# Low parts of w1 and w3 moved from GpSimd to VectorE; low parts of the mix weights and shared chunks cut into pieces and placed elsewhere

### What does this kernel compute?

```python
def layer0(x):
    x = x + LN(attention(LN(x)))          # 32 heads of 8, 8 kv heads, causal
    h = silu(LN(x) @ W1.T) * (LN(x) @ W3.T)
    return x + LN(fwht(h) @ W2.T)         # 1024 hidden
def layer1(x):
    y = LN(x); ys = shifted_by_one(y)
    k = (y*tmk + ys*(1-tmk)) @ Wk.T + bk  # v alike
    r = silu(y*tmr + ys*(1-tmr)) @ Wr.T + br
    wkv = running_weighted_mean(k, v)     # a recurrence over the 512 tokens
    x = x + LN((wkv * r) @ Wo.T + bo)
    return x + LN(experts(LN(x)) + sigmoid(LN(x) @ seg) * shared(LN(x)))  # 32 experts, top 4; shared of 704
```

### What was edited?

The low parts of w1 and w3 are made by VectorE in eight pieces of 128x512, in attention's slot 16 (`NG`), and not by GpSimd. The cast and subtraction of the four mix weights are cut from one instruction each into eight, and begin after the rows of batch 1 are ready. A chunk's low part is three pieces instead of one. The chunks' low parts are at other places of GpSimd's program, and the high parts at other places of ScalarE's. The counts waited for follow.

```diff
@@ gpsimd, attention slot
-                if after in (3, 4):
-                    raw, hi, lo = ((w1raw, w1hi, w1lo), (w3raw, w3hi, w3lo))[after - 3]
-                    pool.wait_ge(w13_hi, after - 2)
-                    for k in range(DC):
-                        pool.tensor_tensor(lo[:, k, :], raw[:, k, :], hi[:, k, :].bitcast(F32),
-                                           ALU.subtract).then_inc(w13_lo, 1)
@@ gpsimd, after attention
             pool.wait_ge(pv_done, NG)
-            pool.tensor_copy(rwhi[:, :, :, :], rwraw[:, :, :, :]).then_inc(rw_hi, 1)
-            pool.wait_ge(rw_hi, 1)
-            pool.tensor_tensor(rwlo[:, :, :, :], rwraw[:, :, :, :], rwhi[:, :, :, :].bitcast(F32),
-                               ALU.subtract).then_inc(rw_lo, 1)
+            pool.wait_ge(rows_ready, 2 * TPB)
+            for w in range(4):
+                for k in range(DC):
+                    pool.tensor_copy(rwhi[:, w, k, :], rwraw[:, w, k, :]).then_inc(rw_hi, 1)
+            for w in range(4):
+                for k in range(DC):
+                    pool.wait_ge(rw_hi, DC * w + k + 1)
+                    pool.tensor_tensor(rwlo[:, w, k, :], rwraw[:, w, k, :],
+                                       rwhi[:, w, k, :].bitcast(F32), ALU.subtract)\
+                        .then_inc(rw_lo, 1)
@@ gpsimd, chunk_low
-                pool.tensor_tensor(chunk(c, 1), sraw[:, c % 2, :], chunk(c, 0).bitcast(F32),
-                                   ALU.subtract).then_inc(m_lo_ready, 1)
+                for part in range(3):
+                    f = slice(part * D, (part + 1) * D)
+                    pool.tensor_tensor(chunk(c, 1)[:, f], sraw[:, c % 2, f],
+                                       chunk(c, 0)[:, f].bitcast(F32),
+                                       ALU.subtract).then_inc(m_lo_ready, 1)
@@ gpsimd, order of the program
                 mix_low(0, q)
+            pool.wait_ge(h_lo_done, B * HC)
+            chunk_low(0)
+            chunk_low(1)
             power(8)
+            chunk_low(2)
             power(9)
-            chunk_low(0)
+            pool.wait_ge(rows_ready, 4 * TPB)
             wkv_low(pool, 0, 0)
+            chunk_low(3)
             mix_low(1, 0)
             mix_low(1, 1)
             wkv_low(pool, 0, 1)
             mix_low(1, 2)
-            chunk_low(1)
             power(10)
-            chunk_low(2)
             power(11)
-            for c in range(3, SHARED):
-                chunk_low(c)
+            chunk_low(4)
+            chunk_low(5)
@@ vector
+            def weights_low(w):
+
+                raw, hi, lo = ((w1raw, w1hi, w1lo), (w3raw, w3hi, w3lo))[w]
+                dve.wait_ge(w13_hi, w + 1)
+                for k in range(DC):
+                    for c in (slice(0, HID // 2), slice(HID // 2, HID)):
+                        dve.tensor_tensor(lo[:, k, c], raw[:, k, c], hi[:, k, c].bitcast(F32),
+                                          ALU.subtract).then_inc(w13_lo, 1)
                 if n == NG:
+                    weights_low(0)
+                    weights_low(1)
                     split_low(0, 0)
@@ scalar, order of the program
-            chunk_high(0)
-            chunk_high(1)
+            for c in range(4):
+                chunk_high(c)
             wkv_high(0, 0)
+            chunk_high(4)
             columns(1)
...
             exponents(1)
-            chunk_high(2)
+            chunk_high(5)
             apply_rows(0, 0)
-            chunk_high(3)
             split_high(3, 0)
             wkv_high(1, 0)
             copy_logits(0)
             shift(1, 1)
-            chunk_high(4)
             wkv_high(1, 1)
...
             shared_unit(0)
-            chunk_high(5)
             shared_unit(1)
@@ tensor
-            pe.wait_ge(w13_lo, 2 * DC)
+            pe.wait_ge(w13_lo, 4 * DC)
```

More of the change, by code:

```diff
@@ L619, in load_chunk @@
                 if c >= 2:
-                    sp.wait_ge(m_lo_ready, c - 1)
+                    sp.wait_ge(m_lo_ready, 3 * (c - 1))
                 else:
@@ L1837, in chunk_high @@
                 if c == 0:
-                    act.wait_ge(rw_lo, 1)
+                    act.wait_ge(rw_lo, 4 * DC)
                 else:
@@ L2296, in keys @@
             def keys(b):
-                pe.wait_ge(rw_lo, 1)
+                pe.wait_ge(rw_lo, 4 * DC)
                 pe.wait_ge(xt_ready, 2 * b + 2)
@@ L2372, in shared_up @@
                 if b == 0:
-                    pe.wait_ge(m_lo_ready, c + 1)
+                    pe.wait_ge(m_lo_ready, 3 * (c + 1))
                 for w in range(2):
```

### What does the profiler show before the change?

The page is one execution under the profiler, slowest core; times in us unless marked ns, Lnnn a source line. Parts: engine busy times, 40 slices in busy tenths (PEclk is TensorE's granted clock), DMA queues, the critical chain, the costliest instruction groups (busy, mean ns, idle before and its releaser), DMA issues.

```text
span 543.0 us, 9973 instructions
## 1 busy us (share of the span) xinstructions
PE 442.8 (82%) x3396; PEld 303.9 (56%) x3396; DVE 350.6 (65%) x853; ACT 270.9 (50%) x534; POOL 234.1 (43%) x312
## 2 busy tenths in 40 slices
PE   7987999999977698797984194597979899999754
PEld 3764455555433387676873172366768666666443
DVE  5966687887751548646468869895663455555336
ACT  7645767776686342323751460524352456556402
POOL 7874453444648304301400463127547055555600
PEclk9977999999998879897998577597989999999958
DMA  8445231111600289000000101599713355444182
GB/s 223 122 108 153 72 78 35 46 47 35 193 7 2 77 251 308 0 1 1 1 1 0 30 1 58 148 239 265 236 52 111 84 136 139 130 130 121 63 312 80
DMA packets 51674, 55.63 MB, mean 102 GB/s; under 512 B 10080, under 2 KB 42729, under 8 KB 51624
## 3 DMA queue, kind: packets, MB, share of 16 engines
q1 hardware_dynamic: 47176, 46.26, 31.5%
q0 software_dynamic: 4448, 8.73, 4.7%
HBM read 35.22 MB, written 21.73 MB: 105 GB/s over the span
## 4 chain that ended last, share of the span: by engine, by line
PE 48%; DVE 23%; issue 7%; ACT 6%; SPq 6%; DMA 6%; POOL 3%; DVEq 0%; ACTq 0%; POOLq 0%
PE ps L2426 7%; PE ps L2192 5%; PE ps L2142 5%; PE ps L2180 4%; PE ps L2451 4%; PE ps L2121 4%; PE ps L2181 3%; PE ps L2182 3%; PE ps L2407 3%; DVE st L1016 3%; PE ps L2100 2%; SPq L551 2%; PE ps L2154 2%; DVE h_lo L1184 2%; DMA max_parts_scratch<-m_cols 2%
## 5 line engine op out<-in xcount | busy, mean ns | idle before, releaser
L1747 ACT ACTIVATE probs<-ps 128x512 f32<-128x512 f32 x160 | 87.2, 598 | 41.0 <-PE ps L2121 40.0
L1117 DVE TENSOR_REDUCE negm<-ps 128x2 f32<-128x1024 f32 (+1 forms) x64 | 67.5, 1082 | 16.2 <-PE ps L2110 16.1
L884 POOL DMA_INDIRECT y_slots_scratch<-yblk,ids x48 | 47.2, 984 | 48.7 <-issue 28.1
L699 POOL TENSOR_TENSOR rstd<-ve,halfneg 128x4 f32<-128x4 f32 x15 | 15.6, 1041 | 118.9 <-DVE ve L1035 52.2
L2142 PE MATMUL ps<-probs,v_all 128*32 128x128 f32 (+3 forms) x512 | 50.5, 473 | 4.8 <-DVE att L1145 3.4
L2121 PE MATMUL ps<-q_ring,k_all 64*128 64x512 f32 (+3 forms) x256 | 41.0, 377 | 11.4 <-ACT probs L1747 7.0
L2100 PE MATMUL ps<-k_all,q_ring 64*128 64x512 f32 (+3 forms) x256 | 47.0, 379 | 3.5 <-DMA q_ring<-q_ring 2.4
L1788 ACT CAST h_hi<-hf 128x512 fp32r<-128x512 f32 x28 | 17.4, 621 | 60.7 <-DVE hf L1175 60.7
L2121 PEld LDWEIGHTS ps<-q_ring,k_all 64*128 64x128 f32 x256 | 21.1, 189 | 44.4 <-ACT probs L1747 30.7
L1519 DVE COPY xcol<-ps 128x256 f32<-128x256 f32 x48 | 20.4, 425 | 35.7 <-PE ps L2407 35.7
L1175 DVE TENSOR_TENSOR hf<-sg,ps 128x512 f32<-128x512 f32 x28 | 19.2, 686 | 35.1 <-PE ps L2182 19.5
(11 more groups left out here) (354 smaller groups left out, 1371.5 us busy)
## 6 DMA issues: line engine op xcount, KB each, us to landing
x_sorted_scratch<-pad SPq DMA_DIRECT2D x6, 1072.0 KB, 12.6
xblk<-x_sorted_scratch SPq DMA_DIRECT2D x96, 67.0 KB
wgu<-in_moe_w SPq DMA_DIRECT2D x4, 1536.0 KB, 17.6
ycomb<-y_slots_scratch SPq DMA_DIRECT2D x8, 512.0 KB, 6.7
q_ring<-q_parts_scratch SPq DMA_DIRECT2D x60, 64.0 KB
wd<-in_moe_w SPq DMA_DIRECT2D x1, 3072.0 KB, 19.2
sraw<-in_moe_w SPq DMA_DIRECT2D x6, 384.0 KB, 3.2
q_parts_scratch<-qparts SPq DMA_DIRECT2D x4, 512.0 KB, 4.8
```

The lines of the kernel that those rows point to most:

```text
L884: pool.indirect_dma_start(out=y_slots, out_offset=bass.IndirectOffsetOnAxis(ap=ids[:, i:i + 1], axis=0), in_=yblk[:, i % YR, :], in_offset ...
L1117: dve.tensor_reduce(negm[:, par, :, hp, qt], pair_of, AX.X, ALU.max, negate=True).then_inc(s1_read, 1)
L1747: act.activation(probs[:, par, u, :], ps[:, col_unit(g, u), :], ACT.Exp)\
```

### How fast was the old version?

| what | value |
|---|---|
| median time of 3 runs | 545.49 us |
| span of the profiled execution | 543.0 us |
| TensorE busy | 442.8 us (82%) |
| VectorE busy | 350.6 us (65%) |
| ScalarE busy | 270.9 us (50%) |
| GpSimd busy | 234.1 us (43%) |
| TensorE busy and granted clock, 202 to 213 us | 11.00 of 11.00 us, 1.00 |
| TensorE busy and granted clock, 213 to 223.7 us | 5.89 of 10.70 us, 1.00 |
| TensorE busy and granted clock, 290 to 312 us | 4.09 of 22.00 us, 0.62 |
| GpSimd, low part of w1 (two of 128x1024) | 4.68 us from 161.98 us |
| GpSimd, low part of w3 (two of 128x1024) | 4.66 us from 170.57 us |
| GpSimd, low parts of chunks 0 to 5 | from 300.92, 323.27, 326.80, 343.26, 352.17 and 358.49 us; 1.80 to 2.33 us each |

### What did the forecast say?

In the middle layers VectorE's short steps between two products, stretched beside large GpSimd subtractions, set the end, not TensorE's columns. Sum: 545.5 - 6.3 - 4 - 1.5 + 1 + 0.3, about 535 us, range 530 to 541.

### Did it help?

Run time went down by 2.4%.

The kernel with the change took 531.22 us (median of 4 runs, 529.11 to 534.58), against 545.27 us before (4 runs, 543.33 to 547.73): ratio 0.9759, 95% interval 0.9720 to 0.9797, 14 us less. The execution profiled after is the 534.58 us one, span 532.8 us.

A forecast was written before the change was run, and what follows sets the result against it.

The forecast's parts named there:

- The mix weights: Middle layers, hidden units: cutting and delaying their cast and subtraction saves 4.8 us TensorE idle, about 1.5 us slow matmuls: 6.3 us.
- the hidden unit's low part of 2.17 us: Middle layers: VectorE step read as stretched from 0.69 us by the 4.92 us mix weights subtraction; TensorE then idle 1.37 us.
- the pieces let VectorE in: Mix weights, after batch 1's rows: VectorE gets in between pieces, waiting one piece, about 0.6 us, each time.
- the slack in front of each down product: Hidden units: over 1 us of slack each, so waits of one piece, about 0.6 us, stay hidden.
- `nmr` (a small layer norm step), the rows behind it and the scan: Around 301 to 327 us: one part in the way gone at each place, giving about 4 us.
- The two low parts in the routing: Shared chunks' low parts that fell in the routing before the change: perhaps 1.5 us of gain.
- A loss of about 1 us where chunks 4 and 5 run now: Around 338 us: chunks 4 and 5 run beside VectorE's last steps of the scan, costing about 1 us.
- w1 and w3 nearly free: Where VectorE has 9.72 us idle: eight subtractions, 5.6 us, fit; 0.3 us taken for collisions with GpSimd's masking.
- The way to the other side: w3 pieces run past 170 us; finer chunk pieces cost some ten chained VectorE steps 0.6 us each: 547 us.

### Why was the prediction right, and where it was not?

The forecast was 535 us, 530 to 541 us; the kernel took 531.22 us against 545.27 us.

The main cause: large GpSimd instructions, subtractions above all, ran beside short VectorE steps that everything else was waiting for, and each such step stood still until the GpSimd instruction was over (a 128x4 step took 4.55 us beside a subtraction of 4.92 us, and 0.15 us after the change). Undoing this in two stretches made the kernel faster. The mix weights' part alone gave 537.21 us against 546.12 us, and shortened its stretch by 6.76 us (36.22 to 29.46); the shared chunks' part alone gave 537.24 us and shortened its own stretch by 6.43 us (120.68 to 114.25). With the whole change the two stretches take 29.47 and 114.25 us, 13.2 us less together, against 14 us between the medians. The spans of the two profiled executions differ by 10.2 us only (543.0 and 532.8 us): 0.9 us were lost ahead of the two stretches and 2.0 us behind them.

- *The mix weights, said to be worth 6.3 us: 4.8 us of TensorE idle and 1.5 us of slow matmuls.* Right: 6.75 us in the trace, no idle time left, granted clock 1.00 instead of 0.95 in that stretch. One reading behind it was wrong: the hidden unit's low part of 2.17 us was held up by the cast of the mix weights (213.32 to 215.21 us), not by the subtraction, which began at 215.29 us and held up the 128x4 step alone. The change moved and cut both.
- *The reason given, that the pieces let VectorE in between.* True but not needed. One whole subtraction begun after the rows of batch 1 took 537.79 us, and the pieces there 537.21 us; the pieces at the old place took 536.09 us. Either cure alone gives it all here. The forecast named the slack in front of each down product, and then used it only for single pieces; it also covered a low part that took 3.16 us instead of 0.69 us.
- *`nmr` (a small layer norm step), the rows behind it and the scan, said to be worth about 4 us once the chunks' low parts were out of their way.* The size is right: 1.59 + 0.90 + 1.56 = 4.05 us. The 0.90 us of the rows came from elsewhere: they ran beside the low part of the recurrence's result (302.68 to 303.94 us), not beside a chunk's, and the change makes that one wait for the rows. That the sum came out there is luck.
- *The two low parts in the routing, said to be worth perhaps 1.5 us.* This term was mis-sized: 1.84 and 1.74 us became 0.18 and 0.19 us, 3.2 us, and all of it arrived at the addresses of the first batch. The forecast took less than half and gave no reason. There was no slack to lose it in: from the first of the two steps to the addresses VectorE ran one step behind the other, 10.96 us before and 7.74 us after.
- *A loss of about 1 us where chunks 4 and 5 run now.* Near: 0.56 us there, at a small layer norm step and not at the scan's, and 0.34 us at another small step (`nmrz`, beside chunk 2) that the forecast had not counted.
- *w1 and w3 nearly free, 0.3 us.* Right within what can be measured: alone 545.60 us, ratio 1.0003 (0.9970 to 1.0037). They bring nothing either. The eight subtractions took 6.7 us and not 5.6 us, and VectorE had the room for that.
- *The way to the other side: w3's pieces late and many small collisions, 547 us.* It did not come about: VectorE was free again at 166 us and idle for 3.16 us, and the collisions found with the pieces cost 0.2 to 0.6 us each.

The corrected terms make 6.75 + 4.05 + 3.2 - 0.9 = 13.1 us instead of the 10.5 us forecast. The remaining 0.9 us is less than the interval of the comparison (about 2 us on either side). The parts' measured gains, 8.9 us each, add up to more than the whole's 14 us, but each has an interval of about 2.7 to 10.7 us; for the split between them the stretches of the trace decide.

Left open: in the profiled execution TensorE waited 2.6 us at the start of the experts, where the first sorted rows come in, and part of the gain seems to have been given back there. Some experiments show such a wait (2.5 us with the mix weights in pieces at the old place, and with the chunks whole and moved), others don't (0.3 us with the mix weights in pieces at the new place); that execution was also the longest of its kernel's four (534.58 us; the others 529.11 to 531.22 us). No run isolated it.

### What carries over to other kernels?

Look in VectorE's timeline for the same instruction with two lengths, and at what GpSimd does in the longer one; a 128x4 step of 4.55 us is a wait, not work. Then move the GpSimd work to where the step it meets has slack, or cut it so that no wait exceeds one piece: for the mix weights one of the two was enough, and the move cost GpSimd nothing (6.8 us as before), while the eight casts and eight subtractions took it 9.4 us. Moving work to an engine that is idle at that place, as with w1 and w3, brings nothing unless something waited for it.

### What did the runs show of the hardware?

A VectorE step held up by a GpSimd instruction ended only after that instruction, however small the step was: before, the 128x4 `nmr` began at 215.68 us and ended at 220.23 us, the subtraction beside it at 220.21 us. A larger step still needed time of its own behind it: a 128x512 low part, 0.69 us when undisturbed, ended 0.55 us behind the GpSimd cast that had held it up. The Trainium skill, page "SBUF — State Buffer", section "SBUF: two separate sides", says that a VectorE instruction with two SBUF inputs and a GpSimd instruction that reads SBUF contend, and that whichever starts first keeps the other out entirely for the whole instruction. The trace agrees for `nmr`, which reads two: the subtraction had begun at 215.29 us.

It doesn't strike every step. The reciprocals, which have one input, took 3.35 us where chunk pieces ran beside them (from 328.85 us) and 3.36 us before, without them. GpSimd's timeline after, then VectorE's before:

```profile
328.85 4.66 POOL L846 TENSOR_TENSOR schunks<-sraw,schunks 128x256 fp32r<-128x256 f32 x6
...
336.97 3.36 DVE L1231 RECIPROCAL gain<-den 128x256 f32<-128x256 f32 x2
```

But one input is not what spares a step: the cast `topf` in the routing has one too, and it took 1.84 us beside a chunk's low part (from 352.17 us) and 0.18 us without.

The delay goes the other way too. At attention's end, with w1's subtractions on VectorE, GpSimd's masks were stretched. GpSimd's timeline before:

```profile
161.38 0.63 POOL L749 TENSOR_SCALAR_AFFINE_SELECT probs<-probs 128x512 f32<-128x512 f32 x1
```

and after:

```profile
161.70 1.09 POOL L749 TENSOR_SCALAR_AFFINE_SELECT probs<-probs 128x512 f32<-128x512 f32 x1
```

The 0.46 us cost nothing: VectorE's last transposition ahead of the masks and its next split of columns behind them started 9.9 us apart in both profiles (159.98 and 169.91 us before, 159.42 and 169.34 us after).
